# One DRAM array in place of nine for the loads of a kernel bound by TensorE

**Profile.** The page is one execution under the profiler, slowest core; times in us unless marked ns, Lnnn a source line. Parts: engine busy times, 40 slices in busy tenths (PEclk is TensorE's granted clock), DMA queues, the critical chain, the costliest instruction groups (busy, mean ns, idle before and its releaser), DMA issues.

```text
span 69.3 us, 1784 instructions
## 1 busy us (share of the span) xinstructions
PE 66.2 (95%) x599; PEld 62.0 (89%) x599; DVE 30.0 (43%) x53; ACT 26.7 (39%) x47; POOL 10.1 (15%) x12
## 2 busy tenths in 40 slices
PE   5999999999999999999999999999999999999960
PEld 2243999999999999999999999999999999999950
DVE  0006898776877735054053252351450450520230
ACT  2406998888866650230330330320311302303300
POOL 1000007999990000000000000000000000000000
PEclk9999999999999999999999999999999999999999
DMA  0999999999100000220220201202202202202111
GB/s 0 284 304 341 428 434 421 430 425 383 43 0 0 0 9 0 76 76 0 82 74 5 76 24 52 80 5 76 76 0 76 80 5 76 77 4 76 56 57 38
DMA packets 4041, 8.23 MB, mean 119 GB/s; under 512 B 450, under 2 KB 2754, under 8 KB 3650
## 3 DMA queue, kind: packets, MB, share of 16 engines
q1 hardware_dynamic: 4032, 8.13, 31.5%
q10 hardware_dynamic: 2, 0.00, 0.0%
HBM read 6.03 MB, written 2.10 MB: 117 GB/s over the span
## 4 chain that ended last, share of the span: by engine, by line
PE 95%; DVE 0%; issue 0%
PE up_ps L245 41%; PE low_ps L253 40%; PE low_ps L213 4%; PE up_ps L225 3%; PE low_ps L233 2%; PE up_ps L233 2%; PE up_ps L253 2%; PE low_ps L225 1%; DVE out_sb L203 0%; PE wi_ps L233 0%; PE wi_ps L225 0%
## 5 line engine op out<-in xcount | busy, mean ns | idle before, releaser
L136 ACT ACTIVATE hidden<-up_ps 128x512 f32<-128x512 f32 x32 | 19.2, 599 | 34.4 <-PE up_ps L245 34.4
L245 PE MATMUL up_ps<-xt_sb,row_w 128*128 128x128 f32 x256 | 31.3, 275 | 0.0
L253 PE MATMUL low_ps<-w,hidden 128*128 x248 | 30.3, 275 | 0.0
L245 PEld LDWEIGHTS up_ps<-xt_sb,row_w 128*128 128x128 f32 x256 | 29.9, 192 | 0.1
L253 PEld LDWEIGHTS low_ps<-w,hidden 128*128 128x128 f32 x248 | 29.0, 192 | 0.0
L165 DVE SCALAR_TENSOR_TENSOR row_w<-w,wi_ps 128x512 f32<-128x512 f32 x29 | 19.8, 683 | 3.2 <-PE up_ps L245 2.9
L175 DVE TENSOR_TENSOR out_sb<-low_ps,x_sb 128x256 f32<-128x256 f32 x15 | 6.4, 425 | 25.8 <-PE low_ps L253 25.8
L116 POOL TENSOR_TENSOR w<-w_raw,wo_sb 128x512 f32<-128x512 f32 x8 | 9.9, 1284 | 10.3 <-ACT w_raw L132 10.3
L213 PE MATMUL low_ps<-const-bfloat16-1.0 128*128 128x512 bf16 (+1 forms) x7 | 2.9, 594 | 0.8 <-PEq L335 0.8
L158 DVE COPY w<-up_ps 128x512 f32<-128x512 f32 x1 | 0.7, 692 | 5.9 <-PE wi_ps L225 5.9
L213 PEld LDWEIGHTS low_ps<-const-bfloat16-1.0 128*128 128x128 bf16 x7 | 0.9, 135 | 2.1 <-issue 2.1
(11 more groups left out here) (20 smaller groups left out, 13.5 us busy)
## 6 DMA issues: line engine op xcount, KB each, us to landing
x_sb<-x SPq DMA_DIRECT2D x2, 1024.0 KB, 12.6
out<-out_sb SPq DMA_DIRECT2D x15, 128.0 KB, 1.7
xt_sb<-xt SPq DMA_DIRECT2D x1, 1024.0 KB, 8.9
xt_sb<-xt SPq DMA_DIRECT2D x1, 896.0 KB, 6.9
upf_sb<-up_factors SPq DMA_DIRECT2D x2, 320.0 KB, 3.1
downf_sb<-down_factors SPq DMA_DIRECT2D x2, 320.0 KB, 4.7
wi_sb<-wi_t SPq DMA_DIRECT2D x1, 256.0 KB, 5.2
wo_sb<-wo_t SPq DMA_DIRECT2D x1, 256.0 KB, 5.2
```

The source lines that it names most:

```text
L136: act.activation(hidden[:, j, :, :].rearrange("p c t -> p (c t)"), up_ps[j % SLOTS][:, :], ACT.Relu).then_inc(hidden_made, 1)
L245: product = pe.matmul(up_ps[j % SLOTS][:, c * S:(c + 1) * S], row_w1[:, j % SLOTS, c * 128:(c + 1) * 128], xt_sb[:, j, :], start=True, sto ...
L253: product = pe.matmul(into, hidden[:, j, c, :], w2[:, bass.ds(experts[j], 1), c, :].rearrange("p e d -> p (e d)"), start=(c == 0), stop=(c ...
```

**Old kernel.**

- median of 3 runs: 71.77 us (71.17 to 71.94)
- profiled execution: its own time: 71.29 us
- profiled execution: its span: 69.3 us
- TensorE busy (PE): 66.2 us, 95% of the span
- weight loads of TensorE (PEld): 62.0 us, 89%
- VectorE (DVE), ScalarE (ACT), GpSimd (POOL): 30.0, 26.7, 10.1 us
- read from HBM, written: 6.03 MB, 2.10 MB

**Task.**

```python
# x: [32, 128, 128]; wi: [512, 128]; wo: [128, 512]; common_*: rank 16; experts_*: 8 of rank 16
hidden  = x @ wi.T
hidden += 2 * (x @ common_wi_a.T) @ common_wi_b.T
hidden += 2 * (x @ experts_wi_a[ids].T) @ experts_wi_b[ids].T      # one expert per row of the batch
hidden  = relu(hidden)
o  = hidden @ wo.T
o += 2 * (hidden @ common_wo_a.T) @ common_wo_b.T
o += 2 * (hidden @ experts_wo_a[ids].T) @ experts_wo_b[ids].T
return x + o
```

**Change tried.** The nine arrays that SyncE loads from (`up_factors`, `down_factors`, `wi_t`, three of `xt`, two of `x`, `wo_t`) become one flat DRAM array, `pack`, in which they lie one behind the other in the order of the loads. Each transfer reads a contiguous piece of it through a view of the old shape. The eleven transfers, their targets, sizes, order and semaphores are as they were, and `ids` and `out` stay arrays of their own. The concatenation is made on the host, outside the time.

```diff
+PACK = (("up_factors", (ROUNDS, 128, D + F)), ("down_factors", (ROUNDS, 128, F + D)), ("wi_t", (128, F)),
+        ("xt_0", (128, FIRST, S)), ("wo_t", (128, CH, D)), ("xt_1", (128, EARLY - FIRST, S)),
+        ("xt_2", (128, B - EARLY, S)), ("x_0", (128, EARLY, D)), ("x_1", (128, B - EARLY, D)))
-def build(nc, xt_0, xt_1, xt_2, x_0, x_1, ids, wi_t, up_factors, down_factors, wo_t, out):
+def build(nc, ids, pack, out):
...
+        views, begin = {}, 0
+        for name, shape in PACK:
+            size = math.prod(shape)
+            letters = "abc"[:len(shape)]
+            views[name] = pack[begin:begin + size].rearrange(
+                "(" + " ".join(letters) + ") -> " + " ".join(letters), **dict(zip(letters[:-1], shape[:-1])))
+            begin += size
...
-                sp.dma_start(upf_sb[:, r, :], up_factors[r, :, :]).then_inc(upf_in[r], 16)
+                sp.dma_start(upf_sb[:, r, :], views["up_factors"][r, :, :]).then_inc(upf_in[r], 16)
...
-            sp.dma_start(wi_sb[:, :], wi_t).then_inc(wi_in, 16)
+            sp.dma_start(wi_sb[:, :], views["wi_t"]).then_inc(wi_in, 16)
...
+    arrays = {"ids": lay(np.asarray(itok_B_0_7).reshape(1, B)),
+              "pack": np.concatenate([parts[name].ravel() for name, _ in PACK])}
```

More of the change, by code:

```diff
@@ L1 @@
+import math
 import concourse.bass as bass
@@ L86, in _ @@
             for r in range(ROUNDS):
-                sp.dma_start(upf_sb[:, r, :], up_factors[r, :, :]).then_inc(upf_in[r], 16)
+                sp.dma_start(upf_sb[:, r, :], views["up_factors"][r, :, :]).then_inc(upf_in[r], 16)
             for r in range(ROUNDS):
-                sp.dma_start(downf_sb[:, r, :], down_factors[r, :, :]).then_inc(downf_in[r], 16)
-            sp.dma_start(wi_sb[:, :], wi_t).then_inc(wi_in, 16)
[L91 to L96, removed]
+                sp.dma_start(downf_sb[:, r, :], views["down_factors"][r, :, :]).then_inc(downf_in[r], 16)
+            sp.dma_start(wi_sb[:, :], views["wi_t"]).then_inc(wi_in, 16)
+            sp.dma_start(xt_sb[:, 0:FIRST, :], views["xt_0"]).then_inc(xt_in[0], 16)
+            sp.dma_start(wo_sb[:, :, :], views["wo_t"]).then_inc(wo_in, 16)
+            sp.dma_start(xt_sb[:, FIRST:EARLY, :], views["xt_1"]).then_inc(xt_in[1], 16)
+            sp.dma_start(xt_sb[:, EARLY:B, :], views["xt_2"]).then_inc(xt_in[2], 16)
+            sp.dma_start(x_sb[:, 0:EARLY, :], views["x_0"]).then_inc(x_in[0], 16)
+            sp.dma_start(x_sb[:, EARLY:B, :], views["x_1"]).then_inc(x_in[1], 16)
             for n in range(OUT_PAIRS - 1):
@@ L321 @@
     x = np.asarray(x)
-    arrays = {
+    parts = {
         "xt_0": lay(x[0:FIRST].transpose(2, 0, 1)),
@@ L328 @@
         "x_1": lay(x[EARLY:B].transpose(1, 0, 2)),
-        "ids": lay(np.asarray(itok_B_0_7).reshape(1, B)),
         "wi_t": lay(np.asarray(L0_cond_wi).T),
@@ L334 @@
     }
+    assert all(parts[name].shape == shape for name, shape in PACK)
+    arrays = {"ids": lay(np.asarray(itok_B_0_7).reshape(1, B)),
+              "pack": np.concatenate([parts[name].ravel() for name, _ in PACK])}
     nc = bacc.Bacc("TRN2", target_bir_lowering=False, num_devices=1)
```

**Outcome.** Slower: a run takes 0.66% more time than it did.

| | before | after |
|---|---|---|
| median, 22 executions each | 71.37 us (70.68 to 72.62) | 71.62 us (71.14 to 71.98) |
| ratio to before | | 1.0066, 95% interval 1.0044 to 1.0087 |
| profiled execution: its own time, its span | 71.29, 69.3 us | 71.67, 69.7 us |

The kernel became a little slower. The ratio leaves out executions far above the fastest of their kernel, and before had some of those; the medians of all executions differ by 0.25 us, 0.35%. The loss is thus some 0.3 to 0.7%, 0.25 to 0.5 us. The busy times of the engines hardly moved (PE 66.2 us in both).

The account below looks back on a forecast made before the run. The prediction took TensorE's work to bound the kernel, with transfers acting only on the stretch before 9.51 us. From 71.77 us, less or more 0.3 us, it took 71.7 us, range 70.9 to 72.4 us.

Parts of the forecast that it names:

- what the change touches: All loads: no transfer, byte, packet or issue is removed, only addresses differ; nothing touched carries the main part of the time.
- within 1% as the likeliest case: Whole kernel: chance 0.62 for within 1%, 0.19 for faster and 0.19 for slower by over 1%.
- the path: TensorE's up and down matmuls run gapless from 9.51 us, 95% of the span; transfers act only ahead, giving at most 0.5 us.
- landing times should stay near what they are: Loads: a factor load stays near 3.1 us, the second piece of the transposed input near 6.9 us.
- the price of a small delay: First loads: placement making them 10% quicker or slower means 0.3 us on 3.1 us, 0.4% of the time.
- an alternative in which everything is 1 us late: Strongest slower case: neighbouring transfers crowd memory, factor loads land about 1 us later, second transposed-input piece late too: about 72.8 us.

**Why the prediction was right about the work and wrong about the loss.**

**The main cause.** With all loads in one array the kernel took 71.62 us against 71.37 us, and the loss sits at one transfer: rows 2 to 15 of the transposed input (896 KB), for which TensorE waited 0.3 us in the changed kernel's trace. With this one transfer issued one place earlier, ahead of the output weights, and the array left as it was, the kernel took 71.18 us against 71.24 us for the nine arrays measured beside it (ratio 1.0001, 0.9966 to 1.0035). The same swap with nine arrays gave nothing that can be measured (71.27 us against 71.27 us, 1.0004, 0.9965 to 1.0043). What makes the loads later out of one array is open.

**How the wait becomes time.** Behind that transfer nothing was made up. From the first matmul that reads it to the start of VectorE's last addition it took 67.44 - 11.61 = 55.83 us in the changed kernel's trace. The same stretch took 55.83 or 55.84 us in four other traces whose landings differed by 0.8 us: with gaps between the pieces, with the pieces in the old order, with the factors alone in one array, and with nine arrays declared in the order of the loads. The end is the landing plus a constant whenever TensorE waits for it.

**What moves the landing.** The lag comes from the factor loads ahead. In all seven traces with the old order of issues the 896 KB landed 3.77 to 3.80 us after the second down factors. In five of them (one array as changed, with gaps and in the old order, the factors alone in one, nine arrays in the order of the loads) TensorE began its rows 1.69 to 1.75 us after the same landing, and then waited 0.2 to 0.3 us for the 896 KB. This wait is what the earlier issue removes: in the two traces with it VectorE's last addition started 59.31 us (one array) and 59.36 us (nine) after the second down factors had landed, in place of 59.65 to 59.68 us in the five. In the other two of the seven (before, and all but the factors in one array) TensorE's first products were slow, 3.0 and 3.3 us for sixteen against 2.0 to 2.7 us elsewhere, and no later transfer was waited for.

**Right: what the change touches.** The prediction said that no transfer, packet or issue goes away. The traces show the same issue times up to the 896 KB, the same 4041 packets and the same 66.2 us of TensorE work. It also gave within 1% as the likeliest case. That 71.62 us lies close to the 71.7 us it named is luck: it started from 71.77 us, the median of 3 executions, while 22 executions of the kernel before gave 71.37 us. It stood for a gain of 0.07 us, and a loss of 0.25 us was measured.

**Wrong: the path.** The prediction said that from 9.51 us on TensorE runs without a gap, so that the transfers can act only ahead of that. The loss arose behind it. The first matmul of the rows started at 9.44 us before and 9.48 us after; the first one of row 2 was due at 67.06 - 55.83 = 11.23 us before and started at 11.61 us after. These 0.38 us are the whole difference between the ends of the two traces (67.06 and 67.44 us). An unbroken run of matmuls hides the transfers that come in time for it. (The 95% of the span that the prediction gave to this run is TensorE's busy share of the whole span; from 9.51 us to its end it is 83%.)

**Wrong: "landing times should stay near what they are".** This was argued from equal packets, and it did not hold in the traces of before and after: the down factors went from 4.7 to 5.4 us and the 896 KB from 6.9 to 7.6 us. Single executions scatter as much as that. The second down factors landed at 6.87 to 7.79 us in the four traces with all loads in one array, and at 7.13 to 7.79 us in the three with nine arrays. That one array makes the landings later on average is therefore not shown by the traces; it is inferred from the times. With one array in the old order of issues (as changed, with gaps, with the pieces in the old order) 1 of 47 executions ended below 71.1 us, and with the nine arrays of before 30 of 86 beside them.

**Wrong: the price of a small delay.** The prediction put 10% on the first loads at 0.3 us either way, around no change, and named the 896 KB only as part of an alternative in which everything is 1 us late. Yet the row had the edge in it. Before the change this transfer landed at 4.01 + 6.9 = 10.9 us, and its first use was at 11.2 us: 0.3 us of slack. A delay of 0.65 us, 7.55 against 6.9, therefore costs some 0.3 us, while landings of this transfer alone that are as much earlier give nothing back. With a slack that thin the forecast should have leaned to slower; by how much, one trace could not tell, as the slack in it was there partly because the first products were slow. An earlier landing of all loads does pay: in the fastest execution with gaps, where they came 0.2 to 0.4 us earlier up to the 896 KB and the products were quick, the end came 0.5 us earlier than in the trace of before.

**What is shown and what stays open.** Shown: all loads in one array cost 0.6 to 0.7% by the ratios, and 0.35 to 0.56% by the medians of all executions, in three forms (as changed 71.62 us, ratio 1.0066; with gaps of up to 2 MiB between the pieces 71.64 us, 1.0056; with the pieces in the old order 71.61 us, 1.0069). So neither touching pieces nor their order explains it. The factors alone in one array cost nothing that can be measured (71.26 us; 0.9996, 0.9960 to 1.0032), and all but the factors 1.0019 (71.36 us; 0.9985 to 1.0054). Open: what makes the loads later, and whether it is the one array as such or any placement other than that of the kernel before. The places of the arrays in memory are not in the trace, and nine arrays declared in the order of the loads came out between (71.47 us; 1.0028, 0.9999 to 1.0058).

**What to carry to other kernels.**

A tuned order of loads has a slack for each transfer, and it is read as first use minus landing; where it is a few tenths of a microsecond, a later landing shows as a loss, and an earlier landing of that transfer alone shows as nothing. A slack from one trace holds for that execution: both the landing and the moment at which the engine is ready move. Put the transfer with the least slack ahead of one whose user can wait: here one swapped line brought the one array level with the nine, as far as could be measured. Don't merge arrays for tidiness in a kernel that starts on its loads without timing it, and don't judge landings by a single profiled execution.

**What the runs showed of the hardware that was not expected.**

Landing times scatter between executions as much as they differ between kernels. The same 896 KB took from 6.66 us (gaps between the pieces, an execution of 70.78 us) to 7.55 us (as changed, 71.67 us) from the same issue time. Behind the second down factors the landing was steady, 3.77 to 3.80 us in seven traces; the scatter arose ahead of that.

TensorE's early pace scatters as well. The same product (32x512, float32) took 1,214 ns at 3.75 us and 588 ns from 6.19 us on in the trace of before; with gaps between the pieces it was at 587 ns by 4.22 us. The granted clock reads 1.00 in all these stretches, and the warm-up ahead of them was the same 2.93 us.

A few packets are slow. By the packet records of the traces, of the 512 packets of 2,560 bytes that bring the factors most took 102 ns (85% at most that before, 87% after), and a few took up to 1,265 ns before and 1,131 ns after. Added up over 102 ns, the excess of the 512 packets was 14.6 us before, 13.2 us after and 11.6 us with gaps, so the sum doesn't tell one array from nine, and it is not shown that these packets set the landings. HBM Reference in the Trainium skill (section Latency) gives an HBM access 0.2 us on average and 2 us at high load; most of these packets took less than the first and none more than the second.

The 16 completions of the 896 KB were spread over 0.9 us before and 1.2 us after, and after the change TensorE started 0.05 us behind the last of them. DMA: Bandwidth & Descriptors in the Trainium skill (section Why a DMA increments its semaphore by 16 and not by 1) says the same, that the engines finish independently and only the full count means that all has landed; the traces agree.
